# Gate context averaged on x, its product taken for even tokens only

### Which function is being tuned?

```python
def causal_ema(b, tau_raw):
    alpha = jnp.exp(-jax.nn.softplus(tau_raw))
    def step(h, bt):
        h = alpha * h + bt
        return (h, h)
    ...
ctx = causal_ema(x, tau_ctx)
gate_in = jnp.concatenate([x, ctx], axis=-1)
wg = jax.nn.sigmoid(jnp.einsum('btc,ec->bte', gate_in, Wg) + bg)
gated = x * wg
h1 = gelu(jnp.einsum('btc,hc->bth', x, Wn1) + bn1)
mod = 0.5 + jax.nn.sigmoid(jnp.einsum('bth,dh->btd', h1, Wn2) + bn2)
traces = vmap(lambda tau, m: causal_ema(gated * m[..., None], tau))(tau_raws, moveaxis(mod, -1, 0))
temporal = jnp.einsum('dbtc,dc->btc', traces, softmax(blend, axis=0))
gate = jax.nn.sigmoid(jnp.einsum('btc,ec->bte', temporal, Wtemp) + btemp)
soma = gelu(jnp.einsum('btc,ec->bte', x, Wsoma) + bsoma)
out = layernorm(jnp.einsum('btc,ec->bte', soma * gate, Wout)) * gamma + beta
```

### Which lines change?

The context average is now a scan over x itself (in `attP`, where the turned x2 stands), done on VectorE before the hidden layer uses the bank. Its even tokens are split into a high and a low part (`ctxh` by ScalarE, `ctxl` by VectorE), and TensorE multiplies them by `Wc` into `attP[:, 1]`. ScalarE copies this product into the first half of the gate's bank and, times alpha, into the second half (`context_put`). TensorE then adds `Wx x` for the even tokens to the first half and `(Wx + Wc) x` for the odd tokens to the second (`Wa`, 512 more columns in the weight tiles), reading x2h and x2l at every second token. No scan over `tailP` is left; the tanh waits for the sums, and `gate` reads and writes in the even and odd order. The low matmul of the mods takes 128 rows of which the upper 64 are zero weights. Stages are in another order in the lists of all engines; at the start and the end TensorE gets matmuls with the identity whose results are not used (`spin`).

```diff
-        WH, WL = sb("WH", [P, WC], F32R), sb("WL", [P, WC], F32R)
+        WH, WL = (sb(n, [P, WC + CT * D], F32R) for n in ("WH", "WL"))
+        Wa = packed(WC, CT, D)
...
-        x2hP, x2lP = sb("x2h", [P, CT, NB, PAD + S], F32R), sb("x2l", [P, CT, NB, PAD + S], F32R)
-        x2h, x2l = x2hP[:, :, :, PAD:], x2lP[:, :, :, PAD:]
-        before_h, before_l = x2hP[:, :, :, PAD - 1:PAD - 1 + S], x2lP[:, :, :, PAD - 1:PAD - 1 + S]
+        x2h, x2l = sb("x2h", [P, CT, NB, S], F32R), sb("x2l", [P, CT, NB, S], F32R)
+        ctxh, ctxl = (sb(n, [P, CT, NB, S // 2], F32R) for n in ("ctxh", "ctxl"))
...
# ScalarE
+                def context_high(k):
+                    need(act, scan_dv, (s + 1) * 4 + (k + 1) * NB)
+                    need(act, cx_ps, (s + 1) * 2)
+                    act.copy(ctxh[:, k], attP[:, k, :].rearrange("p (b i q) -> p b i q", b=NB, q=2)[:, :, :, 0])\
+                       .then_inc(ctxh_sb, 1)
+
+                def context_put(e):
+                    need(act, cx_ps, (s + 2) * 2)
...
+                    if z:
+                        need(act, y_dv, (s - 1) * 4 + 2 * e + 2)
+                    elif r:
+                        need(act, soma_sb, s * 2 + e + 1)
+                    c = attP[:, 1, e * S:(e + 1) * S]
+                    act.copy(tailP[:, e, 0:S], c)
+                    act.activation(tailP[:, e, S:], c, ACT.Copy, scale=alphaX[:, 0:1]).then_inc(put_sb, 1)
...
# TensorE
                 def hidden():
+                    need(pe, ctxl_dv, (s + 1) * 2 + 1)
...
                 def mods():
                     pe.matmul(attP[:, 0, :], Wn2h[:, :], hs[:, :], start=True, stop=False)
-                    pe.matmul(attP[:, 0, :], Wn2l[low, :], hs[low, :], start=False, stop=True).then_inc(m_ps, 1)
+                    pe.matmul(attP[:, 0, :], Wn2l[:, :], hs[:, :], start=False, stop=True).then_inc(m_ps, 1)
...
+                def context_product(e):
+                    need(pe, ctxl_dv, (s + 2) * 2)
+                    for k in range(CT):
+                        ins = thrice(attP[:, 1, e * S:(e + 1) * S], blocks(Wg, CT + k, e), (ctxh[:, k], ctxl[:, k]),
+                                     k == 0, k == CT - 1)
+                    ins.then_inc(cx_ps, 1)
...
                 def gate_sums(e):
-                    for k in range(CT):
-                        thrice(tailP[:, e, :], blocks(Wg, CT + k, e), both(x2h, x2l, k), k == 0, False)
-                    for k in range(CT):
-                        ins = thrice(tailP[:, e, :], blocks(Wg, k, e), both(before_h, before_l, k),
-                                     False, k == CT - 1)
+                    need(pe, put_sb, (s + 1) * 2 + e + 1)
+                    for q, w in enumerate((Wg, Wa)):
+                        for k in range(CT):
+                            h, l = (v[:, k].rearrange("p b (i q) -> p b i q", q=2)[:, :, :, q] for v in (x2h, x2l))
+                            at = blocks(w, k, e)
+                            for v, x in zip((at[0], at[1], at[0]), (h, h, l)):
+                                ins = pe.matmul(tailP[:, e, q * S:(q + 1) * S], v, x, start=False,
+                                                stop=(k == CT - 1 and x is l), skip_group_check=True)
                     ins.then_inc(g_ps, 1)
...
                 def turn_mods():
+                    need(pe, put_sb, (s + 2) * 2)
...
# VectorE
-                def context(t):
-                    need(dve, g_ps, (s + 1) * 2 + t + 1)
+                def context(k):
+                    need(dve, x2l_dv, (s + 1) * 2 + k + 1)
                     for b in range(NB):
-                        v = tailP[:, t, b * S:(b + 1) * S]
+                        v = attP[:, k, b * S:(b + 1) * S]
                         dve.tensor_tensor_scan(v, alphaX[:, 0:1].to_broadcast([P, S]), v, 0.0,
                                                ALU.mult, ALU.add).then_inc(scan_dv, 1)
+                def context_low(k):
+                    need(dve, ctxh_sb, (s + 1) * 2 + k + 1)
+                    dve.tensor_tensor(ctxl[:, k], attP[:, k, :].rearrange("p (b i q) -> p b i q", b=NB, q=2)[:, :, :, 0],
+                                      ctxh[:, k].bitcast(F32), ALU.subtract).then_inc(ctxl_dv, 1)
...
                 def gate(t):
-                    dve.scalar_tensor_tensor(out=gT[:, pa, t, :], in0=tailP[:, t, :], scalar=1.0,
-                                             in1=x2T[:, t].rearrange("p b s -> p (b s)"),
+                    g = gT[:, pa, t, :].rearrange("p (b i q) -> p b i q", b=NB, q=2)
+                    dve.scalar_tensor_tensor(out=g, in0=tailP[:, t, :].rearrange("p (q b i) -> p b i q", q=2, b=NB),
+                                             scalar=1.0, in1=x2T[:, t].rearrange("p b (i q) -> p b i q", q=2),
                                              op0=ALU.add, op1=ALU.mult).then_inc(g_dv, 1)
...
# TensorE, the order of a steady step, its last part
-                t.hidden()
-                t.near_unit(19)
-                t.far(0)
-                t.gate_sums(0)
-                t.mods()
-                t.near_unit(20)
-                t.near_unit(21)
-                t.gate_sums(1)
-                t.near_unit(22)
-                t.near_unit(23)
-                t.turn_mods()
-                t.far(1)
+                t.far(0)
+                t.hidden()
+                t.near_unit(18)
+                t.context_product(0)
+                t.context_product(1)
+                t.far(1)
+                t.near_unit(19)
+                t.mods()
+                t.near_unit(20)
+                t.gate_sums(0)
+                t.near_unit(21)
+                t.near_unit(22)
+                t.gate_sums(1)
+                t.turn_mods()
+                t.near_unit(23)
```

More of the change, by code:

```diff
@@ L451, in _ @@
             second.add(14)
+            second.add(15)
             second.next_keys_low()
-            second.add(15)
             second.leaving()
+            second.residual_beta()
             def steady(t):
@@ L475, in steady @@
                 t.add(15)
+                t.residual_beta()
                 t.leaving()
-                t.residual_beta()
+                t.next_keys_low()
             with pool.Fori(0, (PAIRS - 4) // 2) as i:
@@ L776, in _ @@
             first.x2_whole(1)
-            near_high(range(12, 16))
[L778 to L786, removed]
+            near_high(range(8, 12))
+            second.exps(0)
+            first.context_high(0)
+            first.next_keys_high()
+            second.exps(1)
+            first.context_high(1)
+            first.hidden_shift()
+            second.prob_high(0)
+            second.prob_high(1)
+            first.hidden_gelu()
+            first.context_put(0)
+            first.hidden_high()
+            near_high(range(12, 16))
+            first.context_put(1)
             first.mods_tanh()
             first.keep_mods()
+            first.gate_tanh(0)
             first.gate_tanh(1)
             first.keep_turned_mods()
-            second.keep_gated(0)
-            second.keep_gated(1)
             second.x2_high(0)
@@ L795, in _ @@
             second.x2_high(1)
+            second.keep_gated(0)
             second.x2_whole(1)
+            second.keep_gated(1)
             second.soma_gelu(0)
+            second.context_high(0)
+            weights_high(2)
+            second.context_high(1)
             second.soma_gelu(1)
             second.hidden_shift()
+            second.context_put(0)
             second.hidden_gelu()
             second.hidden_high()
+            second.context_put(1)
+            second.next_keys_high()
             second.mods_tanh()
+            second.gate_tanh(0)
             second.keep_mods()
-            second.next_keys_high()
-            second.gate_tanh(0)
             second.gate_tanh(1)
-            weights_high(2)
             second.keep_turned_mods()
             def steady(t):
+                t.sum_high(0)
+                t.sum_high(1)
                 t.exps(0)
-                t.sum_high(0)
                 t.exps(1)
-                t.sum_high(1)
                 t.soma_gelu(0)
-                t.soma_gelu(1)
                 t.prob_high(0)
                 t.prob_high(1)
+                t.soma_gelu(1)
                 t.temporal_tanh(0)
@@ L823, in steady @@
                 t.gated_high(0)
+                t.gated_high(1)
                 t.keep_gated(1)
-                t.next_keys_high()
-                t.gated_high(1)
                 t.x2_high(0)
                 t.x2_whole(0)
+                t.squares(0)
                 t.x2_high(1)
                 t.x2_whole(1)
-                t.squares(0)
+                t.context_high(0)
                 t.squares(1)
+                t.context_high(1)
                 t.variance()
@@ L836, in steady @@
                 t.hidden_high()
+                t.context_put(0)
                 t.mods_tanh()
+                t.context_put(1)
                 t.keep_mods()
                 t.gate_tanh(0)
```

(229 more changed lines are left out.)

143 lines of the change are left out of this document (72 added, 71 removed).

### Where does the old version spend its time?

The page is one execution under the profiler, slowest core; times in us unless marked ns, Lnnn a source line. Parts: engine busy times, 40 slices in busy tenths (PEclk is TensorE's granted clock), DMA queues, the critical chain, the costliest instruction groups (busy, mean ns, idle before and its releaser), DMA issues.

```text
span 644.4 us, 11933 instructions
## 1 busy us (share of the span) xinstructions
PE 619.7 (96%) x3638; PEld 542.9 (84%) x3638; DVE 561.2 (87%) x1083; ACT 344.4 (53%) x738; POOL 456.8 (71%) x333
## 2 busy tenths in 40 slices
PE   5899899999999999999999999999999999999984
PEld 3787798888989888898988889888888988889874
DVE  6999788898988889898998979899897989979976
ACT  4853564656446455654646465464646546473323
POOL 2249758869596885949678594967859497695771
PEclk9799899999999999999999999999999999999998
DMA  7340120313023031312203131130314013100001
GB/s 276 117 147 1 66 83 34 116 66 114 33 86 93 33 114 63 116 33 76 103 33 114 47 132 33 67 112 33 114 33 146 33 65 108 41 1 1 34 1 66
DMA packets 14927, 48.01 MB, mean 75 GB/s; under 512 B 1938, under 2 KB 2104, under 8 KB 14904
## 3 DMA queue, kind: packets, MB, share of 16 engines
q1 hardware_dynamic: 14904, 47.73, 21.6%
HBM read 39.30 MB, written 8.42 MB: 74 GB/s over the span
## 4 chain that ended last, share of the span: by engine, by line
PE 88%; DVE 6%; ACT 2%; POOL 2%; issue 1%; DMA 1%; SPq 0%; DVEq 0%; POOLq 0%; ACTq 0%
PE nearP L943 13%; PE tailP L909 11%; PE tailP L911 11%; PE tailP L910 11%; PE attP L968 8%; PE recP L1056 8%; PE attP L920 5%; PE recP L1114 3%; PE attP L909 2%; PE attP L910 2%; PE attP L911 2%; PE recP L920 2%; PE recP L1113 2%; PE recP L1117 2%; PE recP L1115 2%; POOL acc L372 1%
## 5 line engine op out<-in xcount | busy, mean ns | idle before, releaser
L372 POOL TENSOR_TENSOR acc<-acc,prod 128x960 f32<-128x960 f32 (+14 forms) x240 | 292.2, 1218 | 75.1 <-DVE prod L1511 62.6
L1511 DVE TENSOR_TENSOR prod<-nearP,gT 128x384 f32<-128x384 f32 (+10 forms) x351 | 173.5, 514 | 13.7 <-PE nearP L943 12.0
L943 PE MATMUL nearP<-ms,near 128*128 128x256 f32 (+4 forms) x512 | 150.4, 366 | 0.3 <-DVE prod L1511 0.3
L943 PEld LDWEIGHTS nearP<-ms,near 128*128 128x128 f32 x512 | 87.5, 190 | 15.1 <-issue 4.9
L909 PE MATMUL tailP<-x2h,WH 128*128 128x512 f32 x192 | 77.3, 403 | 0.0
L911 PE MATMUL tailP<-x2l,WH 128*128 128x512 f32 x192 | 76.0, 396 | 0.0
L910 PE MATMUL tailP<-x2h,WL 128*128 128x512 f32 x192 | 75.9, 395 | 0.0
L968 PE MATMUL attP<-kT,xT 128*128 128x256 f32 x240 | 60.9, 400 | 3.6 <-DVE WL L1470 2.9
L1056 PE MATMUL recP<-gn,lv 128*128 128x256 f32 x256 | 63.4, 379 | 0.1
L379 POOL TENSOR_TENSOR rstd<-varE,negHalf 128x4 f32<-128x4 f32 x15 | 15.3, 1019 | 67.1 <-ACT varE L691 67.1
L968 PEld LDWEIGHTS attP<-kT,xT 128*128 128x128 f32 x240 | 46.7, 200 | 11.4 <-issue 3.1
(11 more groups left out here) (193 smaller groups left out, 1574.5 us busy)
## 6 DMA issues: line engine op xcount, KB each, us to landing
xT<-in_x_chn SPq DMA_DIRECT2D x16, 512.0 KB, 3.4
kT<-in_f_chn SPq DMA_DIRECT2D x16, 512.0 KB, 5.3
kn<-in_f_pos SPq DMA_DIRECT2D x16, 512.0 KB, 3.3
xn<-in_x_pos SPq DMA_DIRECT2D x16, 512.0 KB, 3.4
out<-y SPq DMA_DIRECT2D x15, 512.0 KB, 2.7
bias<-bias_rows SPq DMA_DIRECT2D x15, 256.0 KB, 4.5
prod<-in_weights SPq DMA_DIRECT2D x1, 640.0 KB, 6.7
acc<-in_weights SPq DMA_DIRECT2D x1, 512.0 KB, 5.6
```

Of the source, the lines that this page charges most:

```text
L372: pool.tensor_tensor(d, d, src, ALU.add).then_inc(near_pool, 1)
L943: ins = pe.matmul(p[:, at:at + CHN * k], near[:, j, t * P:(t + 1) * P], ms[:, pr, :].rearrange("p (c k) -> p c k", k=CH)[:, :, 0:k], start ...
L1511: dve.tensor_tensor(dst, src, gv, ALU.mult).then_inc(near_dv, 1)
```

### What were the times without the change?

| | before |
|---|---|
| median of 3 runs | 646.4 us |
| the profiled execution's own time | 646.21 us |
| span of the profile | 644.4 us |
| PE busy / PEld busy | 619.7 / 542.9 us |
| DVE busy | 561.2 us |
| ACT busy | 344.4 us |
| POOL busy | 456.8 us |
| matmuls | 3638 |
| chain that ended last | PE 88%, DVE 6%, ACT 2%, POOL 2% |

### What was predicted before the run?

The prediction took TensorE to bound the steady part: 646.4 - 20 (gate and context matmuls) - 3 (mods and warmer start) + 4 (waits for VectorE) = 627 us, 8 times in 10 between 616 and 641.

### Did it help?

Slower: a run takes 2.3% more time than it did.

The changed kernel takes 661.5 us (median of 4 runs, 659.76 to 661.87) beside 646.2 us before: a ratio of 1.023, 95% interval 1.0209 to 1.0252, slower. The profiled execution took 661.6 us, its span is 659.8 us.

The account below looks back on a forecast made before the run.

Parts of the forecast that it names:

- The step that failed: TensorE's gate and context matmuls: 4.3 us per pair instead of about 5.6, some 20 us less, if stepped reads cost nothing.
- The case on the other side: Gate sums on TensorE: strided moving operand halves the rate, 1.4 us more per pair, near 666 us; slower given 0.10.
- TensorE bounds the kernel: Steady part before the change: TensorE busy for all 38.00 of 38 us at full clock, VectorE for 33.46.
- The rest of the price: TensorE per pair: 36 matmuls of 256 columns at 0.12 us, 4.3 us; new period 36.3 to 36.5 us.
- the warmer start: Start of the kernel: with the mods' full-height second matmul, 2 to 4 us less in all, only estimated.
- The added ops: Per pair: six ScalarE ops of 256 columns, some 2.3 us; two VectorE subtractions, 0.9 us added.
- The waits that were feared: TensorE waiting for VectorE through the longer chain in the attP bank: 0.2 to 0.3 us per pair.

### Why was the prediction wrong?

The forecast was 627 us, 616 to 641, and the kernel takes 661.5 us.

The main cause: TensorE took twice as long for the float32r matmuls whose moving operand (the one that streams past the weights) was read at a step. The 24 gate matmuls of a pair read every second token, and each takes 0.23 us where one of 256 neighbouring columns takes 0.12 us. With halves of a sequence read in place of even and odd tokens, so that only the step was gone, the kernel took 620.8 us, and with even and odd tokens stored apart, the computation whole and every write in the order of storage, 619.9 us. With only such a step put into 12 other matmuls of a pair of the kernel before, it took 688.4 us.

The step that failed: "1.3 us less per pair, some 20 us over the 15 periods, if moving data read at every second element cost no more". The condition was named, and given nine chances in ten, though no row read bore on it: the price of 0.12 us was taken from matmuls that read neighbours. What it measured: 24 x 0.11 = 2.6 us more than priced, so the gate went from 5.7 to 6.9 us per pair in place of 4.3. The case on the other side, that the step would halve the rate, for which near 666 us was given, is what happened. Its figure was 4.5 us high. It counted 1.4 us more per pair for the gate, where 6.9 - 5.7 = 1.2 us were measured. And 646.4 + 14 x 1.4 = 666 leaves out that the two matmuls of the mods (the factors on the traces) got cheaper. Their second one takes 128 rows since the change. From the start of the first to the start of the unit behind them it is 294.10 - 293.36 = 0.74 us before and 301.81 - 301.35 = 0.46 us after:

```profile
293.36 0.39 PE L1129 MATMUL attP<-hs,Wn2h 128*128 128x512 f32 x1
293.67 0.50 PE L1130 MATMUL attP<-hs,Wn2l 64*128 64x512 f32 x1
294.10 0.74 PE L943 MATMUL nearP<-ms,near 128*128 128x256 f32 x4
```

```profile
301.35 0.39 PE L1176 MATMUL attP<-hs,Wn2h 128*128 128x512 f32 x1
301.58 0.39 PE L1177 MATMUL attP<-hs,Wn2l 128*128 128x512 f32 x1
301.81 0.40 PE L988 MATMUL nearP<-ms,near 128*128 128x256 f32 x2
```

The two terms, 1.2 - 0.28 = 0.9 us per pair, are most of the 1.02 us by which the period grew (37.78 to 38.80 us).

The Trainium skill, page "Advanced Engine Details and Errata", section "SBUF Cachelines", states that SBUF has lines of 16 bytes and that at least two accesses to a line are needed to absorb the latency of the memory. If two are also enough, every second float32 would be read at the full rate; the measured spacing, 0.23 against 0.12 us, says otherwise. So does a version whose gate matmuls read two neighbouring tokens and leave out the next two, again two accesses to a line: 0.23 us apart, and 661.6 us for the kernel.

What held:

- TensorE bounds the kernel. In a steady stretch it is busy for 38.0 of 38 us before, and for 37.9 after and in the two versions without a step (620.8 and 619.9 us).
- The rest of the price. In the version of 619.9 us, without a step, the gate takes 1.4 + 2 x 1.4 = 4.2 us (forecast 4.3) and the period is 36.12 us (forecast 36.3 to 36.5, and 0.2 to 0.3 on top for waits). The gate saves 1.5 us there and not 1.3, since before it took 5.7 us and not 5.6. The mods' 0.28 us per pair come to some 4 us over the 15 periods, which is the upper end of what the forecast gave to them and the warmer start together.
- The added ops: 0.8 us of VectorE and 2.4 us of ScalarE per pair, forecast 0.9 and 2.3.
- The waits that were feared, through the longer chain in the attP bank, did not come: with VectorE busy for 35.3 of 38 us in the version of 619.9 us, TensorE was still busy for 37.9. The 0.2 to 0.3 us per pair for them were too much. So the 627 us was some 7 us high even for a kernel whose reads cost nothing extra.

From the 646.3 us of the kernel before to 619.9 us are 26.5 us, and the period, which fell from 37.78 to 36.12 us, explains 14 x 1.66 = 23.2 us. The rest lies at the start and the end. From 60 to 98 us TensorE was busy for 35.1 us at a mean granted clock of 0.96 before (1.00 is the upper level, 2.4 GHz), and for 37.7 us at 1.00 in the version of 619.9 us. The order of the stages, the mods' full height and the extra matmuls at both ends were not tested alone, so what each of them gives is open.

### What carries over to other kernels?

Count columns at half rate for a float32r matmul whose moving operand takes single elements or pairs and skips as many or more, and price it from a row that reads in the same pattern: halving the columns by taking every second one gave TensorE nothing. Other types were not tested. Let the engine that writes the operand sort it, reading PSUM at a step and writing in the order of storage, which cost ScalarE and VectorE nothing here (0.59 and 0.68 us per 512 elements, as without). Where a sum hangs on "if this costs no more", look for a row that bears on it before giving it nine chances in ten.

### What did the runs show of the hardware?

- In float32r matmuls, runs of 8 or 12 neighbours read at the full rate though data between them is skipped, and runs of 10 or 14 do not. The near units (matmuls of the traces) read the first 8, 10, 12, 14 or 16 of every 16 tokens. In the timeline of the kernel before, each followed by the same states matmuls, 384 and 320 columns:

```profile
314.85 0.34 PE L943 MATMUL nearP<-ms,near 128*128 128x384 f32 x1
315.02 1.02 PE L1056 MATMUL recP<-gn,lv 128*128 128x256 f32 x4
...
317.50 0.34 PE L943 MATMUL nearP<-ms,near 128*128 128x320 f32 x1
317.67 1.89 PE L1056 MATMUL recP<-gn,lv 128*128 128x256 f32 x8
```

  and in the changed kernel, 512 and 448 columns:

```profile
310.12 0.40 PE L988 MATMUL nearP<-ms,near 128*128 128x512 f32 x1
310.36 1.89 PE L1013 MATMUL attP<-kT,xT 128*128 128x256 f32 x8
...
315.90 0.39 PE L988 MATMUL nearP<-ms,near 128*128 128x448 f32 x1
316.13 0.60 PE L965 MATMUL recP<-ident,gT 128*128 128x128 f32 x4
```

  Runs of 10 cost as runs of 12 (0.17 us), runs of 14 as runs of 16 (0.23 and 0.24 us), and two matmuls on runs of 8, 256 columns each, take 0.23 us together (301.81 to 302.04 us in the changed kernel). With the gate sums of 256 columns, 0.23 us apart for single elements at a step of two or four and for pairs, all fit one reading: a run's whole groups of four neighbours go at full rate, and what is left over counts double (10 = 8 + 2 x 2 = 12, 14 = 12 + 2 x 2 = 16). That is a fit to these patterns, not a cause that was isolated. For 10 and 14 it rests on 0.02 to 0.03 us per matmul above the full rate. Where a run starts in memory was not tested: the gate before read x2h one token earlier at no cost (0.23 us for 512 columns), but in only two long runs per matmul.
- A float32r op of ScalarE whose write goes back and forth between two stretches of SBUF 1 KB apart took 1.10 us for 512 elements, against 0.59 us in the order of storage; one of VectorE, whose second input jumped in the same way as its write, 1.12 against 0.68 us. No run had such a write in another type. Reads of PSUM with such jumps (the soma's gelu, the gate product, hs) cost nothing: 0.70 us with and without for the gelu.
